# Attention scores from two float32r parts, two heads side by side in the rows of the array

## The chip, the cores and the metric

The kernel runs on one core of one Trainium2 chip. The metric is device time in microseconds, as the median of several executions. The trace is of one further execution, taken with the hardware profiler.

## The reference, cut to what matters

Two transformer layers run over x (2 sequences of 1024 tokens, 256 channels, 16 heads of 16). Layer 0 is conditioned by shift, scale and gate vectors and has an MLP of 1024; layer 1 has attention and two conditioned norms, without an MLP. Both attend in full over 1024 tokens, in float32:

```python
attn = jnp.einsum('bhnd,bhmd->bhnm', q, k) * scale           # layer 0; layer 1 has no scale here
attn = jnp.where(mask[:, None, :, :], attn, -1000000000.0)   # layer 0 only
attn = jax.nn.softmax(attn, axis=-1)
out = jnp.einsum('bhnm,bhmd->bhnd', attn, v)
```

So there are 2 layers x 2 sequences x 16 heads score matrices of 1024 x 1024, each with an inner size of 16.

## The kernel before, in words

**Units, items, steps.** A unit is one layer of one sequence (UNITS = 4). A unit has 4 groups of HG = 4 heads, and each group is worked in 2 halves of QW = 512 queries: 8 items a unit. An item has KT = 8 steps, one for each 128 keys. That makes 256 steps. `schedule` (L57) writes one list of events by hand; every engine walks the same list and takes its own events, so each engine's order is fixed.

**Scores twice.** The scores are computed twice. Once with the queries in the rows of the result (`smax`, L543 and L550 on TensorE), so that VectorE can take a row maximum out of PSUM (`smax`, L877 and L881). This runs LEAD = 13 steps ahead. Once with the keys in the rows (`st`, L560 and L568), where the maximum is subtracted inside the matmul, so that ScalarE only takes an exponential (`st`, L685 and L692). Each step has 4 of each, a head apiece, all with 512 columns moving. Then `pv` (L571 and L583) multiplies the exponentials of the step before with the values, 4 heads in 4 column strips of the array, in float32.

**Three bf16 parts.** TensorE takes bf16 here, so q and k are split into three bf16 parts each (`split`, L853 on VectorE for two of them, L1039 on GpSimd for the other 30): four linked instructions. The parts go through DRAM (`store_parts`, L417) and come back as 6 blocks of 16 rows, BLOCKS = (3, 2, 1): all pairs of parts that matter, one pair a row block, so that one matmul sums them. Row 96 carries the mask, rows 97 to 99 the three parts of the negated maximum. `load_group` (L429) issues this for each group of heads, 9 DMAs and 3 more where the mask is new, into one of SLOTS = 3 buffers `qs`, `ks`; the rows of ones in `ks` are filled once by GpSimd. The maxima of an item go VectorE (`neg`) to GpSimd (`neg`, 4 instructions) to TensorE (`mrow_`, a transpose of 48 columns, L557) to ScalarE (L683) to three DMAs (`put_max`, L464) into rows 97 to 99 of `qs`.

**Buffers.** Scores and all side results share 7 PSUM banks in turn (`wait_bank`, L371): the filling of a bank waits until its content of seven fillings ago has been taken. An eighth bank, `acc`, belongs to `pv`.

**Side work.** Between the scores of a step and its `pv` the list puts the rest: projections `qk` (L531), `v` (L539) and `proj` (L609), MLP `fc1` (L621) and `fc2` (L631), transposes, norms. A round of the MLP (one `tb`, a quarter of the tokens) is spread over 8 steps: four steps with an `fc1`, one with two `fc2`. There are 8 rounds. The middle steps of many items have no side work; "plain step" below means those. Before the first step come a preamble of 52 maxima and the work of the first projections.

Of the kernel before, what the change touches and what calls it, by code (L numbers as in the profile page):

```python
# [9 lines left out]
F32 = mybir.dt.float32  # L10
BF16 = mybir.dt.bfloat16
# [28 lines left out]
BLOCKS = (3, 2, 1)  # L40
ROW_MASK = sum(BLOCKS) * HD
ROW_MAX = ROW_MASK + 1
ROWS = ROW_MAX + 3
# [13 lines left out]
def schedule():  # L57
# [76 lines left out]
    for u in range(UNITS):  # L134
# [16 lines left out]
        for i in range(ITEMS):  # L151
            for s in range(KT):
# [11 lines left out]
                plan += [st[0], *sm[0], st[1], *sm[1], st[2], *sm[2], st[3], *sm[3], *extra]  # L164
# [43 lines left out]
def build(nc, x, cT, mask, adaT, WgT, WbT, qkvT0, qkvT1, projT0, projT1, fc1T, fc2T, cols, rows, out):  # L208
# [18 lines left out]

    q_parts = nc.dram_tensor("q_parts", (2, 3, QH, C, QW), BF16, kind="Internal").ap()
    k_parts = nc.dram_tensor("k_parts", (2, 3, C, N), BF16, kind="Internal").ap()

    mask_rows = nc.dram_tensor("mask_rows", (3, 2, N), BF16, kind="Internal").ap()

    with ExitStack() as ctx:
# [24 lines left out]
        mpart = sb("mpart", [P, 2, 3, HG * TQ], BF16)  # L258
        mrow = sb("mrow", [3 * HG * TQ, 2, P], BF16)
# [6 lines left out]
        gi = sb("gi", [P, 2, 2, BW])  # L266
        wqkv = [sb(f"wqkv{i}", [P, CC, 3 * C]) for i in range(LAYERS)]
# [26 lines left out]
        mk = otok[:, :, :].rearrange("p t c -> p (t c)").bitcast(BF16)[0:3, 0:2 * N].rearrange("p (s n) -> p s n", s=2)  # L294
# [64 lines left out]
        def loads(u, g):  # L359

            n = u * GROUPS + g
            before = loads(*divmod(n - SLOTS, GROUPS)) if n >= SLOTS else 0
            return before + (QH + 1) * (len(BLOCKS) + (1 if new_mask(u, g) else 0))
# [31 lines left out]
        def _(sp):  # L395
            def load_x(b, th):
                sp.dma_start(xs[:, b * TT + 4 * th:b * TT + 4 * th + 4, :],
                             x[b, th * 512:(th + 1) * 512].rearrange("(t p) c -> p t c", p=P)).then_inc(x_in[b][th], 16)
# [18 lines left out]
            def store_parts(u, j):  # L417
# [9 lines left out]
                sp.dma_start(dst.rearrange("r c n -> c r n"), parts[:, (n - 1) % 2, :, :]).then_inc(stored[(n - 1) % 2], 16)  # L427

            def load_group(u, g):  # L429
# [8 lines left out]
                if n < SLOTS:  # L438
                    sp.wait_ge(ones_done[n], 1)
# [6 lines left out]
                r0 = 0  # L446
                for r, w in enumerate(BLOCKS):

                    for qh in range(QH):
                        q = q_parts[u % 2, r:r + 1, qh, group, :].rearrange("r (d h) n -> d r (h n)", d=HD)  # L450
                        sp.dma_start(qs[s][r0:r0 + w * HD, qh, :, :].rearrange("p h n -> p (h n)"),  # L451
                                     q.to_broadcast([HD, w, HG * QW])).then_inc(loaded[s], 16)
                    k = k_parts[u % 2, 0:w, group, :].rearrange("r (d h) n -> d r (h n)", d=HD)
                    sp.dma_start(ks[s][r0:r0 + w * HD, :, :].rearrange("p h n -> p (h n)"), k).then_inc(loaded[s], 16)
                    r0 += w * HD
                if new_mask(u, g):
                    m = kind(u)
                    for qh in range(QH):
                        sp.dma_start(qs[s][ROW_MASK:ROW_MASK + 1, qh, :, :],
                                     mask_rows[m:m + 1, 0:1, qh * QW:(qh + 1) * QW].to_broadcast([1, HG, QW])).then_inc(loaded[s], 16)  # L460
                    sp.dma_start(ks[s][ROW_MASK:ROW_MASK + 1, :, :],
                                 mask_rows[m:m + 1, 1:2, :].to_broadcast([1, HG, N])).then_inc(loaded[s], 16)

            def put_max(u, i):  # L464
# [29 lines left out]
        def _(pe):  # L494
# [48 lines left out]
            def smax(e):  # L543
                _, u, i, m = e
                n = counts[e]
                h, qt, kh = m // 8, m // 2 % 4, m % 2
# [3 lines left out]
                pe.matmul(wait_bank(pe, e)[:, :], qs[s][0:ROW_MAX, i % 2, h, qt * P:(qt + 1) * P], ks[s][0:ROW_MAX, h, kh * 512:(kh + 1) * 512],  # L550
                          start=True, stop=True).then_inc(mx_full, 1)

            def mrow_(e):
# [80 lines left out]
            pe.wait_ge(identity_done, 2)  # L634
# [11 lines left out]
        def _(act):  # L646
# [494 lines left out]
```

## Time and profile before

| | us |
|---|---|
| median of 3 runs | 1082.79 |
| lowest and highest | 1082.76, 1089.21 |
| span of the profiled execution | 1085.9 |
| TensorE busy, share of the span | 1029.0, 95% |
| VectorE busy | 823.9, 76% |
| ScalarE busy | 659.6, 61% |
| GpSimd busy | 277.1, 26% |

The busy time of an engine is the union of its instructions, modelled ends included. A TensorE matmul of 512 columns shows about 0.38 us, but the next starts 0.22 us later, so starts tell the rate, not durations. PEld is the loading of the stationary operand. An fp32 matmul is recorded as two loads and two matmuls.

### The profile page before, as it was taken

The page shows a single profiled execution, that of the slowest core. Times are in us where ns is not written, and L with a number is a line of the kernel's source. Part 1 is how long each engine was busy: PE and PEld are TensorE (multiplying, and loading weights), DVE is VectorE, ACT ScalarE, POOL GpSimd, SP SyncE. Part 2 cuts the span into 40 slices and gives each one's busy share as a digit, 9 for nine tenths or more (in the row PEclk, how much of TensorE's full clock was granted, in tenths as well). Part 3 has the DMA queues.
Part 4 walks back from the last instruction along what each step waited for, and adds up shares of the span by engine and source line. Part 5 has one row for each costly group of instructions (what it writes and reads, how often), then busy time and mean ns, then how long its engine had stood idle before and what let it go on. Part 6 is the DMA issues. An engine that isn't in the chain of part 4 may idle for free.

```text
span 1085.9 us, 16212 instructions
## 1 busy us (share of the span) xinstructions
PE 1029.0 (95%) x5392; PEld 437.9 (40%) x5392; DVE 823.9 (76%) x1543; ACT 659.6 (61%) x1314; POOL 277.1 (26%) x422
## 2 busy tenths in 40 slices
PE   5787999999999999998899999999998999999995
PEld 3542333333444554553234445554432443323332
DVE  5689888888788666676577976667766889998825
ACT  1012677777567667665566585677555666677782
POOL 6784400000004123115700141223264001100002
PEclk9898999999999999998999999999998999999998
DMA  7525640024120300001723003000017030300001
GB/s 262 132 88 117 145 101 2 1 52 69 27 34 2 59 2 1 1 1 44 157 36 60 1 2 59 2 1 1 15 59 160 2 59 21 65 16 2 1 2 39
DMA packets 31700, 51.56 MB, mean 47 GB/s; under 512 B 6929, under 2 KB 25435, under 8 KB 29954
## 3 DMA queue, kind: packets, MB, share of 16 engines
q1 hardware_dynamic: 30910, 48.81, 20.0%
q10 hardware_dynamic: 708, 1.72, 0.4%
q8 instruction: 43, 0.70, 0.3%
q14 instruction: 39, 0.32, 0.1%
HBM read 35.43 MB, written 14.69 MB: 46 GB/s over the span
## 4 chain that ended last, share of the span: by engine, by line
PE 76%; DVE 8%; POOL 5%; issue 5%; DMA 4%; SPq 2%; ACT 0%; POOLq 0%; DVEq 0%
PE acc L583 20%; PE bank L568 19%; PE bank L550 17%; PE bank L621 5%; PE bank L631 5%; DVE mx L881 4%; PE bank L531 2%; PE bank L539 2%; PE bank L609 2%; DVE xn L839 2%; POOL parts L1050 1%; POOL qf L1048 1%; DMA ks<-mask_rows 1%; PE bank L592 1%; SPq L451 1%
## 5 line engine op out<-in xcount | busy, mean ns | idle before, releaser
L881 DVE TENSOR_REDUCE mx<-bank 128x1 f32<-128x512 f32 x1024 | 636.0, 683 | 139.6 <-PE bank L550 138.2
L692 ACT ACTIVATE prob<-bank 128x512 f32<-128x512 f32 x1024 | 530.1, 605 | 193.5 <-PE bank L568 193.2
L550 PE MATMUL bank<-ks,qs 97*128 97x512 bf16 x1024 | 390.9, 387 | 13.0 <-DMA ks<-mask_rows 9.3
L568 PE MATMUL bank<-qs,ks 100*128 100x512 bf16 x1024 | 388.1, 385 | 3.3 <-DMA qs<-mrow 2.3
L583 PE MATMUL acc<-prob,va 128*17 128x512 f32 x2048 | 272.5, 604 | 0.5 <-ACT prob L692 0.5
L568 PEld LDWEIGHTS bank<-qs,ks 100*128 100x128 bf16 x1024 | 99.4, 98 | 319.9 <-issue 106.8
L550 PEld LDWEIGHTS bank<-ks,qs 97*128 97x128 bf16 x1024 | 101.6, 99 | 114.5 <-DMA ks<-mask_rows 10.0
L1059 POOL TENSOR_SCALAR mpart<-negm 128x16 bf16<-128x16 f32 x32 | 7.0, 217 | 393.7 <-DVE negm L888 393.7
L583 PEld LDWEIGHTS acc<-prob,va 128*17 128x17 f32 x2048 | 34.0, 95 | 83.6 <-ACT prob L692 61.3
L531 PE MATMUL bank<-hT,wqkv 128*128 128x512 f32 x128 | 62.7, 631 | 3.9 <-ACT hT L666 2.8
L1082 POOL TENSOR_SCALAR gi<-gi 128x512 f32<-128x512 f32 x32 | 19.9, 621 | 179.1 <-ACT ge L721 179.1
L699 ACT ACTIVATE oraw<-acc 128x512 f32<-128x512 f32 x32 | 19.2, 599 | 73.5 <-PE acc L583 73.5
L621 PE MATMUL bank<-hT,wfc 128*128 128x256 f32 x256 | 60.9, 380 | 0.6 <-DVE mx L881 0.6
L631 PE MATMUL bank<-wfc,ge 128*128 128x256 f32 x256 | 56.9, 380 | 0.0
L676 ACT ACTIVATE qf<-bank,col 128x512 f32<-128x512 f32 x24 | 16.5, 687 | 64.5 <-PE bank L531 42.4
L621 PEld LDWEIGHTS bank<-hT,wfc 128*128 128x128 f32 x256 | 47.8, 189 | 11.5 <-DVE mx L881 3.4
L631 PEld LDWEIGHTS bank<-wfc,ge 128*128 128x128 f32 x256 | 48.1, 190 | 8.2 <-DVE mx L881 1.7
L720 ACT ACTIVATE gi<-bank,col 128x256 f32<-128x256 f32 x64 | 30.4, 475 | 26.6 <-PE bank L621 26.6
L917 DVE TENSOR_TENSOR tmp<-bank,gate 128x256 f32<-128x256 f32 x32 | 13.4, 420 | 37.2 <-PE bank L631 37.2
L1083 POOL TENSOR_TENSOR gi<-gi,ge 128x512 f32<-128x512 f32 x32 | 40.7, 1273 | 2.7
L531 PEld LDWEIGHTS bank<-hT,wqkv 128*128 128x128 f32 x128 | 25.1, 200 | 31.4 <-issue 27.0
L1048 POOL TENSOR_TENSOR qf<-qf,parts 128x512 f32<-128x512 f32 x30 | 35.1, 1168 | 2.5
(93 smaller groups left out, 688.9 us busy)
## 6 DMA issues: line engine op xcount, KB each, us to landing
q_parts<-parts SPq DMA_DIRECT2D x16, 384.0 KB, 2.5
k_parts<-parts SPq DMA_DIRECT2D x16, 384.0 KB, 2.6
qs<-q_parts SPq DMA_DIRECT2D x32, 192.0 KB
ks<-k_parts SPq DMA_DIRECT2D x16, 384.0 KB
qs<-q_parts SPq DMA_DIRECT2D x32, 128.0 KB
ks<-k_parts SPq DMA_DIRECT2D x16, 256.0 KB
xs<-in_x SPq DMA_DIRECT2D x4, 512.0 KB, 10.8
qs<-q_parts SPq DMA_DIRECT2D x32, 64.0 KB
```

What stands on the lines that cost most here:

```text
L531: mm = pe.matmul(bank_[:, :], wqkv[u // B][:, k, side * C + cc * P:side * C + (cc + 1) * P], hT[:, k, th * 512:(th + 1) * 512], start=(k = ...
L539: mm = pe.matmul(bank_[:, 0:C], hT[:, k, t * P:(t + 1) * P], wqkv[u // B][:, k, 2 * C:3 * C], start=(k == 0), stop=(k == CC - 1))
L550: pe.matmul(wait_bank(pe, e)[:, :], qs[s][0:ROW_MAX, i % 2, h, qt * P:(qt + 1) * P], ks[s][0:ROW_MAX, h, kh * 512:(kh + 1) * 512], start=T ...
L568: pe.matmul(wait_bank(pe, e)[:, :], ks[sl][0:ROWS, h, s * P:(s + 1) * P], qs[sl][0:ROWS, i % 2, h, :], start=True, stop=True).then_inc(st_ ...
L583: mm = pe.matmul(acc[h * CW:h * CW + VW, :], va[:, s, (i // 2) * HG + h, :], prob[:, (n - 1) % 2, h, :], start=(s == 0), stop=(s == KT - 1 ...
L621: mm = pe.matmul(bank_[:, f * BW:(f + 1) * BW], wfc1[:, k, c0:c0 + P], hT[:, k, tb * BW:(tb + 1) * BW], start=(k == 0), stop=(k == CC - 1))
L631: mm = pe.matmul(bank_[:, 0:C], ge[:, f, t * P:(t + 1) * P], wfc2[:, f, :], start=(f == 0), stop=(f == FC - 1))
L692: act.activation(prob[:, step % 2, h, :], bank_of(e)[:, :], ACT.Exp).then_inc(exp_done, 1)
L720: act.activation(gi[:, (n - 1) % 2, k, :], bank_[:, k * BW:(k + 1) * BW], ACT.Square, bias=b_)
L881: dve.tensor_reduce(mx[:, item(u, i) % 2, m // 2, m % 2:m % 2 + 1], bank_of(e)[:, :], AX.X, ALU.max).then_inc(mx_out, 1)
L1048: link(pool.tensor_tensor(f, f, parts[:, k, 0, :], ALU.subtract))
L1083: pool.tensor_tensor(g, g, ge[:, 2 * f2:2 * f2 + 2, :], ALU.mult).then_inc(cube_done, 1)
```

## The change

Scores are taken from two float32r parts of q and of k in place of three bf16 parts: BLOCKS = (2, 1), 48 rows of products, one of the mask, two of the maximum: 51 rows. That fits in 64, so the buffers hold two heads on top of each other: two heads of a group in rows 0 to 63, the other two in rows 64 to 127, and each matmul reads one half of the rows. The list puts the two heads of a pair next to each other. A split is two instructions in place of four. The transpose of the maxima is of 64 float32 columns. Bytes of a group in DRAM and SBUF stay equal (half the heads a row, twice the bytes); DMA issues grow from 9 to 12 a group, from 3 to 6 for a new mask, from 3 to 4 for the maxima. The vector `vq` moves into `gi`, and the bf16 identity goes.

```diff
-BLOCKS = (3, 2, 1)
+HALF = 64
+PARTS = 2
+BLOCKS = (2, 1)
 ROW_MASK = sum(BLOCKS) * HD
 ROW_MAX = ROW_MASK + 1
-ROWS = ROW_MAX + 3
+ROWS = ROW_MAX + PARTS
+ROW_ONES = 32
+TILES = P // HALF
+PAIRS = HG // TILES
...
-                plan += [st[0], *sm[0], st[1], *sm[1], st[2], *sm[2], st[3], *sm[3], *extra]
+                plan += [st[0], st[1], *sm[0], *sm[1], st[2], st[3], *sm[2], *sm[3], *extra]
...
-        parts = sb("parts", [P, 2, 3, 512], BF16)
-        qs = [sb(f"qs{i}", [P, QH, HG, QW], BF16) for i in range(SLOTS)]
-        ks = [sb(f"ks{i}", [P, HG, N], BF16) for i in range(SLOTS)]
+        parts = sb("parts", [P, 2, PARTS, 512], F32R)
+        qs = [sb(f"qs{i}", [P, QH, PAIRS, QW], F32R) for i in range(SLOTS)]
+        ks = [sb(f"ks{i}", [P, PAIRS, N], F32R) for i in range(SLOTS)]
...
-                for part in range(3):
-                    sp.dma_start(qs[s][ROW_MAX + part:ROW_MAX + part + 1, qh, :, :].rearrange("o h q -> o (h q)"),
-                                 mrow[part * HG * TQ:(part + 1) * HG * TQ, k, :]).then_inc(mrow_in[k], 16)
+                for n in range(TILES * PARTS):
+                    row_ = n // PARTS * HALF + ROW_MAX + n % PARTS
+                    sp.dma_start(qd[s][row_:row_ + 1, qh, :, :].rearrange("o h q -> o (h q)"),
+                                 mrow[n * PAIRS * TQ:(n + 1) * PAIRS * TQ, k, :]).then_inc(mrow_in[k], 16)
...
-                h, qt, kh = m // 8, m // 2 % 4, m % 2
+                h, qt, kh, tile = m // 16, m // 4 % 4, m // 2 % 2, m % 2
+                rows_ = slice(tile * HALF, tile * HALF + ROW_MAX)
...
-                pe.matmul(wait_bank(pe, e)[:, :], qs[s][0:ROW_MAX, i % 2, h, qt * P:(qt + 1) * P], ks[s][0:ROW_MAX, h, kh * 512:(kh + 1) * 512],
+                pe.matmul(wait_bank(pe, e)[:, :], qs[s][rows_, i % 2, h, qt * P:(qt + 1) * P], ks[s][rows_, h, kh * 512:(kh + 1) * 512],
...
-                pe.matmul(bank_[0:3 * HG * TQ, 0:P], mpart[:, k, :, :].rearrange("p r c -> p (r c)"), idb[:, :],
+                pe.matmul(bank_[0:PARTS * HG * TQ, 0:P], mpart[:, k, :, :, :].rearrange("p t r c -> p (t r c)").bitcast(F32), idf[:, :],
...
+                h, tile = n4 // TILES, n4 % TILES
+                rows_ = slice(tile * HALF, tile * HALF + ROWS)
...
-                pe.matmul(wait_bank(pe, e)[:, :], ks[sl][0:ROWS, h, s * P:(s + 1) * P], qs[sl][0:ROWS, i % 2, h, :],
+                pe.matmul(wait_bank(pe, e)[:, :], ks[sl][rows_, h, s * P:(s + 1) * P], qs[sl][rows_, i % 2, h, :],
...
                 link(pool.tensor_scalar(parts[:, k, 0, :], f, 1.0, 0.0, ALU.mult, ALU.add))
-                link(pool.tensor_tensor(f, f, parts[:, k, 0, :], ALU.subtract))
-                link(pool.tensor_scalar(parts[:, k, 1, :], f, 1.0, 0.0, ALU.mult, ALU.add))
-                pool.tensor_tensor(parts[:, k, 2, :], f, parts[:, k, 1, :], ALU.subtract).then_inc(parts_done[k], 1)
+                pool.tensor_tensor(parts[:, k, 1, :], f, parts[:, k, 0, :], ALU.subtract).then_inc(parts_done[k], 1)
```

## Rows read from the trace of the kernel before

**Rows 1.** The page: engines, busy us (share of the span) xinstructions.
```profile
PE 1029.0 (95%) x5392; PEld 437.9 (40%) x5392; DVE 823.9 (76%) x1543; ACT 659.6 (61%) x1314; POOL 277.1 (26%) x422
```

**Rows 2.** Groups by line: names, shapes xcount | busy us, mean ns | idle before, releasers.
```profile
L881 DVE TENSOR_REDUCE mx<-bank 128x1 f32<-128x512 f32 x1024 | 636.0, 683 | 139.6 <-PE bank L550 138.2
L692 ACT ACTIVATE prob<-bank 128x512 f32<-128x512 f32 x1024 | 530.1, 605 | 193.5 <-PE bank L568 193.2
```

**Rows 3.** Timeline of a plain step: start us, us, engine line operation, tiles, shapes, xcount.
```profile
167.15 0.39 PE L568 MATMUL bank<-qs,ks 100*128 100x512 bf16 x1
167.16 0.10 PEld L550 LDWEIGHTS bank<-ks,qs 97*128 97x128 bf16 x1
167.38 0.38 PE L550 MATMUL bank<-ks,qs 97*128 97x512 bf16 x1
...
167.58 2.06 ACT L692 ACTIVATE prob<-bank 128x512 f32<-128x512 f32 x4 [0.77 <-PE bank L568]
...
167.79 2.49 DVE L881 TENSOR_REDUCE mx<-bank 128x1 f32<-128x512 f32 x4 [0.35 <-PE bank L550]
...
168.69 0.38 PE L550 MATMUL bank<-ks,qs 97*128 97x512 bf16 x1
...
169.00 1.05 PE L583 MATMUL acc<-prob,va 128*17 128x512 f32 x8
...
169.98 0.39 PE L568 MATMUL bank<-qs,ks 100*128 100x512 bf16 x1
```

**Rows 4.** Windows, one for each kind of stretch: length, busy us of each engine, clock, DMA.
```profile
51.80:104.10 52.30, 43.67 (x133) 19.36 (x133) 47.29 (x78) 10.01 (x17) 36.86 (x44) 0.84 0.35 101
104.10:131.40 27.30, 27.22 (x152) 10.23 (x151) 24.22 (x45) 17.57 (x36) 10.14 (x18) 1.00 0.56 107
131.40:267.80 136.40, 136.40 (x783) 42.36 (x786) 120.98 (x207) 100.09 (x200) 6.82 (x27) 1.00 0.27 56
267.80:301.50 33.70, 33.70 (x189) 14.48 (x189) 26.84 (x49) 20.05 (x41) 0.85 (x4) 1.00 0.20 36
301.50:337.80 36.30, 35.41 (x198) 17.33 (x197) 32.58 (x73) 21.43 (x42) 6.43 (x12) 1.00 0.08 13
337.80:484.40 146.60, 145.68 (x777) 76.09 (x776) 99.75 (x182) 100.86 (x215) 38.10 (x54) 1.00 0.07 12
484.40:554.20 69.80, 63.05 (x291) 21.78 (x290) 44.38 (x78) 39.18 (x73) 36.67 (x50) 0.93 0.41 92
...
883.30:960.00 76.70, 75.37 (x421) 27.05 (x421) 71.04 (x139) 51.01 (x101) 11.28 (x24) 1.00 0.16 36
960.00:1034.00 74.00, 74.00 (x422) 23.20 (x421) 66.70 (x118) 54.03 (x108) 2.54 (x12) 1.00 0.01 1
```

**Rows 5.** Timeline: stationary loads of 128 float32 columns, 2 columns moving.
```profile
43.65 2.17 PEld L504 LDWEIGHTS bank<-cs,ge 128*128 128x128 f32 x16
```

**Rows 6.** Timeline: eight float32 matmuls of 512 columns, and what follows them.
```profile
35.09 3.60 PE L531 MATMUL bank<-hT,wqkv 128*128 128x512 f32 x8
...
38.52 3.62 PE L539 MATMUL bank<-wqkv,hT 128*128 128x256 f32 x16
```

**Rows 7.** Groups by line: the two instructions of a GpSimd split that go.
```profile
L1048 POOL TENSOR_TENSOR qf<-qf,parts 128x512 f32<-128x512 f32 x30 | 35.1, 1168 | 2.5
L1049 POOL TENSOR_SCALAR parts<-qf 128x512 bf16<-128x512 f32 x30 | 18.9, 631 | 2.6
```

**Rows 8.** Timeline of the DMA queue: the loading of one group, its last issue.
```profile
536.24 1.24 SPq L451 DMA_DIRECT2D qs<-q_parts  x2
...
543.25 0.55 SPq L461 DMA_DIRECT2D ks<-mask_rows  x1
```

**Rows 9.** Windows: where the clock fell, the last steps, and a block of `fc2`.
```profile
88.00:96.00 8.00, 5.40 (x14) 1.80 (x14) 8.00 (x14) 0.27 (x1) 6.10 (x10) 0.59 0.21 72
1036.00:1048.00 12.00, 12.00 (x75) 2.75 (x73) 0.00 (x0) 12.00 (x26) 0.76 (x4) 1.00 0.01 2
...
363.80:371.00 7.20, 7.20 (x38) 6.07 (x40) 2.62 (x5) 0.81 (x2) 0.00 (x0) 1.00 1.06 170
```

More of the change, by code:

```diff
@@ L10 @@
 F32 = mybir.dt.float32
+F32R = mybir.dt.float32r
 BF16 = mybir.dt.bfloat16
@@ L257, in build @@
         negm = sb("negm", [P, 2, HG * TQ])
-        mpart = sb("mpart", [P, 2, 3, HG * TQ], BF16)
-        mrow = sb("mrow", [3 * HG * TQ, 2, P], BF16)
+        mpart = sb("mpart", [P, 2, TILES, PARTS, PAIRS * TQ], F32R)
+        mrow = sb("mrow", [PARTS * HG * TQ, 2, P])
         oraw = sb("oraw", [P, 2, QW])
@@ L362, in loads @@
             before = loads(*divmod(n - SLOTS, GROUPS)) if n >= SLOTS else 0
-            return before + (QH + 1) * (len(BLOCKS) + (1 if new_mask(u, g) else 0))
+            return before + TILES * (QH + 1) * (len(BLOCKS) + (1 if new_mask(u, g) else 0))
         def item(u, i):
@@ L395, in _ @@
         def _(sp):
+            qd = [q[:, :, :, :].bitcast(F32) for q in qs]
+            kd = [k[:, :, :].bitcast(F32) for k in ks]
             def load_x(b, th):
@@ L438, in load_group @@
                 if n < SLOTS:
-                    sp.wait_ge(ones_done[n], 1)
+                    sp.wait_ge(ones_done[n], TILES)
                 if n >= SLOTS:
@@ L445, in load_group @@
                 group = slice(g * HG * HD, (g + 1) * HG * HD)
[L446 to L462, printed above, removed]
+                for tile in range(TILES):
+                    r0 = tile * HALF
+                    for part, w in enumerate(BLOCKS):
+                        for qh in range(QH):
+                            q = q_parts[u % 2, part:part + 1, qh, group, :].rearrange("r (d t h) n -> t d r (h n)", d=HD, t=TILES)[tile]
+                            sp.dma_start(qd[s][r0:r0 + w * HD, qh, :, :].rearrange("p h n -> p (h n)"),
+                                         q.to_broadcast([HD, w, PAIRS * QW])).then_inc(loaded[s], 16)
+                        k = k_parts[u % 2, 0:w, group, :].rearrange("r (d t h) n -> t d r (h n)", d=HD, t=TILES)[tile]
+                        sp.dma_start(kd[s][r0:r0 + w * HD, :, :].rearrange("p h n -> p (h n)"), k).then_inc(loaded[s], 16)
+                        r0 += w * HD
+                    if new_mask(u, g):
+                        m = kind(u)
+                        for qh in range(QH):
+                            sp.dma_start(qd[s][r0:r0 + 1, qh, :, :],
+                                         mask_rows[m:m + 1, 0:1, qh * QW:(qh + 1) * QW].to_broadcast([1, PAIRS, QW])).then_inc(loaded[s], 16)
+                        sp.dma_start(kd[s][r0:r0 + 1, :, :],
+                                     mask_rows[m:m + 1, 1:2, :].to_broadcast([1, PAIRS, N])).then_inc(loaded[s], 16)
@@ L681, in mrow_ @@
                 if k >= 2:
-                    act.wait_ge(mrow_in[k % 2], 48 * (k // 2))
-                act.activation(mrow[:, k % 2, :], bank_[0:3 * HG * TQ, 0:P], ACT.Identity).then_inc(job_act, 1)
+                    act.wait_ge(mrow_in[k % 2], 16 * TILES * PARTS * (k // 2))
+                act.activation(mrow[:, k % 2, :], bank_[0:PARTS * HG * TQ, 0:P], ACT.Identity).then_inc(job_act, 1)
             def st(e):
-                _, u, i, s, h = e
+                _, u, i, s, n4 = e
+                h = n4 % TILES * PAIRS + n4 // TILES
                 n = counts[e]
@@ L880, in smax @@
                 dve.wait_ge(mx_full, n)
-                dve.tensor_reduce(mx[:, item(u, i) % 2, m // 2, m % 2:m % 2 + 1], bank_of(e)[:, :], AX.X, ALU.max).then_inc(mx_out, 1)
+                h, qt, kh = m % 2 * PAIRS + m // 16, m // 4 % 4, m // 2 % 2
+                dve.tensor_reduce(mx[:, item(u, i) % 2, h * TQ + qt, kh:kh + 1], bank_of(e)[:, :], AX.X, ALU.max).then_inc(mx_out, 1)
             def neg(e):
@@ L1000, in _, with fill @@
             pool.wait_ge(mask_filled, 2)
-            pool.memset(ks[0][ROW_MASK:ROWS, :, :], 1.0).then_inc(ones_done[0], 1)
-            pool.wait_ge(ones_done[0], 1)
+            def fill(s):
+                for tile in range(TILES):
+                    pool.memset(ks[s][tile * HALF + ROW_ONES:(tile + 1) * HALF, :, :].bitcast(F32), 1.0).then_inc(ones_done[s], 1)
+                    pool.wait_ge(ones_done[s], tile + 1)
+            fill(0)
             def ones(s):
```

39 lines of the change are left out of this document (15 added, 24 removed).

## The prediction

> **What bounds the kernel now.** I read the page first [rows 1]: TensorE is busy for 95% of the span, VectorE for 76%, the others far less. A busy TensorE need not be a working one, so the timeline of a plain step comes next [rows 3]. A step repeats every 2.83 us (167.15 to 169.98). Its eight score matmuls start 0.22 us apart: from 167.15 to 168.69 are seven starts, so 0.22 each and 1.76 us for eight. Then `pv` holds the array from 169.00 to 169.98, 0.98 us. Nothing else stands in those 2.83 us. In the same step VectorE works 2.49 us on four maxima and ScalarE 2.06 us on four exponentials. So TensorE is the bound of a plain step, but VectorE is only 12% behind it. Over the whole kernel the reductions of L881 alone are 636.0 us, and the exponentials 530.1 [rows 2]. The windows then show who has slack in which stretch [rows 4]. From 131.4 to 267.8, nearly all plain steps, TensorE has 136.4 of 136.4 us and VectorE 121.0. Where MLP rounds run (337.8 to 484.4) TensorE is full, and VectorE and ScalarE have 100 of 147 each. Where projections of the next unit are split (484.4 to 554.2) TensorE idles for 6.7 us. In the preamble (51.8 to 104.1) VectorE has 47.3 of 52.3 and TensorE 43.7.
>
> What the reader is to see: TensorE can give back at most what brings it down to VectorE in plain steps, and more only where side work keeps TensorE long.
>
> **The change, part by part.**
>
> *Score matmuls.* Before: 1.76 us a step. After: four pairs. The trace has no float32r matmul and no two halves of rows, so I bound a pair from both sides.
> - Below: both halves stream at the pace of bf16 and side by side, and loads hide: 0.22 us.
> - Above: float32r streams as float32 does. Eight float32 records take 3.43 us (35.09 to 38.52), 0.43 each, and a matmul is two records, so 0.86 us a matmul [rows 6]; side by side a pair is 0.86, one after another 1.72.
> - Between them lies the load of the stationary operand. In bf16 it is 0.10 us. A load of 128 float32 columns, with next to nothing moving behind it, comes every 2.17 / 16 = 0.136 us [rows 5]. If loads of a pair go one after the other, a pair can't be faster than 0.27.
>
> That strips of the array work side by side is shown for columns: the eight records of `pv` would be 8 x 0.43 = 3.4 us in a row, and they take 0.98 [rows 3]. For the pace I choose that of bf16: if float32r kept all bits of float32, the change would not have to split its factors in two, and I take a reduced product as one pass. That is an inference, and the rivals price its failure. I take 0.26 us a pair, nearest to the two loads in a row: 1.04 a step in place of 1.76, 0.72 less, of which I count 0.70 because the last load before `pv` has less to hide behind. A plain step is then 2.13 us on TensorE, against 2.49 on VectorE.
>
> *New order of the list.* Two `st`, two `smax` in place of one each. With seven banks a maximum waits for the bank filled seven turns before, which is two reductions back. VectorE has more than 1 us of queued work then, and ScalarE 0.4 us of slack a step. I cost it at nothing; if the cover is gone it shows as VectorE waits of a few tenths a step.
>
> *Splits.* Two linked instructions go, 1.17 + 0.63 = 1.8 us each on GpSimd [rows 7]. They matter only where GpSimd is in the way: in the preamble, and around 484 to 554 and 774 to 838, where it has 36.7 us of work [rows 4] and TensorE waits for the loads behind it.
>
> *DMA.* A group's bytes stay. Issues go from 12 to 18 where the mask is new; 12 take 7.6 us (536.24 to 543.80) [rows 8], so 18 take 11.4. Three such loads are near a path: the first, and those of the third and fourth unit. This gives back 3.8 us of what the splits gain. Other loads come long before their use. The fourth DMA of a maximum (0.6 us) is hidden by LAG and LEAD: four steps, 10 us, lie between.
>
> *Transpose of maxima.* float32 now, two records, some 0.13 us more, 32 times: 4 us at most. I count the 4.
>
> **The sum**, stretch by stretch [rows 4]; where VectorE is next, its busy time plus about 1% is the new length.
> - Preamble: VectorE 47.3 of 52.3, GpSimd ahead of it faster, DMA issues against it: -4.
> - 104.1 to 131.4, VectorE 24.2: -2.
> - 131.4 to 267.8, VectorE 121.0, so 122: -14.
> - 267.8 to 301.5, nine steps with a `v` each: TensorE 33.7 - 9 x 0.70 = 27.4, VectorE 26.8. Two nearly equal engines don't mesh fully, 28.7: -5. Two more such stretches, of 10 and 13 steps (554.2 to 590.8, 837.6 to 883.3): -5.5 and -6.5.
> - 301.5 to 337.8, VectorE 32.6, so 33.3: -3. The same once more in the third unit: -3.
> - MLP rounds, 337.8 to 484.4: in four blocks of two `fc2` (363.8 to 371.0 is one [rows 9]) the others have nearly nothing to do, 4 x 7 = 28 us that stay. The other 118.6 us hold 32 steps: TensorE 118.6 - 22.4 = 96, ScalarE 98, VectorE about 93. Three engines so close, in one fixed order, won't all be full: 102. So 130 in place of 146.6: -16.5. The same in the third unit: -16.5.
> - 484.4 to 554.2, 17 steps: TensorE 63.1 - 11.9 = 51.2, plus eight plain steps at 0.36 more for VectorE, plus 3.3 left of the idle time: 57.4: -12. Its twin from 773.7, 15 steps: -11.
> - 883.3 to 960, VectorE 71.0, so 73.2: -3.5. 960 to 1034, VectorE 66.7, so 67.5: -6.5.
> - After 1036 ScalarE is full, 12.0 of 12.0 [rows 9]: 0.
>
> Together -109, with the 4 of the transposes -105. The profiled execution took 1085.9, so 980.9. The median of the runs is 3.1 lower than that execution, so I forecast **978 us**.
>
> **The rivals.**
> 1. *Loads don't hide within a half.* The trace speaks against it: the load of L550 starts 10 ns after the matmul of L568 on the same rows [rows 3]. That was one full-height bf16 tile after another. If each half must finish before its next load, a pair costs 0.22 + 0.136 = 0.35. Plain steps are then a tie (2.49), and some 110 steps with side work lose 0.36 each: 978 + 40 = 1018. The Trainium skill, page "TensorE: Matmul & The Clock Gate", Part 3, "The mechanism", has loads overlapping running matmuls only when the row group differs; by that rule this rival holds, and the row above disagrees with it.
> 2. *The clock falls.* From 88 to 96 VectorE alone set the pace, TensorE had only maxima to do, and the granted clock was 0.59 in mean, so at 1.2 of 2.4 GHz for most of it [rows 9]. In a new plain step TensorE works 2.13 of 2.5 us, far from that stretch, and in all stretches with `pv` the clock was 1.00 or near [rows 4]. If it fell, a step would take 2 x (1.04 + 0.85) + 0.24 = 4.0 us instead of 2.6. A third of 110 plain steps: +52, 1030.
> 3. *A pair costs what two matmuls cost now*, 0.44: half pace side by side, or full pace one after another. TensorE stays the bound and only splits and idle time bring something, about 11 us: 1072. For it: no row shows two row halves at work. Against it: column strips do [rows 3].
> 4. *The other side: one after another, each waiting for its float32 load.* Place: every L550 and L568. Price: the load of 0.136 and its turnaround can't hide when the halves alternate, I put 0.26 a matmul, 0.52 a pair: 256 x 4 x (0.52 - 0.44) = +82, less 11: 1154. It decides from 0.46 a pair on, where 1024 x 0.02 passes the 11 us gained elsewhere by 1% of the time.
> 5. *float32r streams like float32*, 0.86 a pair side by side: 256 x 4 x (0.86 - 0.44) = +430, less 11: about 1502. Against it: what I said on splitting. For it: the type has 4 bytes, and the only 4-byte matmuls here run at that pace [rows 6].
>
> **How the numbers follow.** Forecast 0.58; rival 1 0.08; rival 2 0.09; rival 3 0.09; rival 4 0.09; rival 5 0.05; 0.02 for what I don't see. The forecast's own range is 955 (pair 0.22, 110 steps gaining 0.16 more, better meshing) to 1010 (pair 0.32 or looser meshing). It and rivals 1 and 2 hold 0.75, so the range reaches over rival 3: 955 to 1075. A measurement of this kernel can tell about 1% from no change, that is 1072 and 1094. Faster: forecast, rivals 1 and 2, a third of rival 3: 0.78. Same: the rest of rival 3 and crumbs: 0.08. Slower: 0.14.
>
> **What would show each step.** In the timeline of a plain step the two starts of a pair should stand some hundredths apart and pairs about 0.26; L550 and L568 should have one record a matmul. VectorE should have 97% or more of a window of plain steps, and an item of eight should last about 20.8 us, not 23.2. The waits of L881 for L550 (138.2 us [rows 2]) should shrink to side-work steps. MLP rounds should last about 32.5 us instead of 36.7. TensorE's idle time at the third unit's first load should shrink. The clock should stay at 1.00 from 104 on. I am wrong if pairs stand 0.44 or more apart, if the clock row shows dips in plain steps, or if VectorE waits there although TensorE is ahead.

## The result, and the profile after

The changed kernel takes 1045.76 us in the median of 4 runs (1042.25 to 1048.1), the kernel before 1082.87: a ratio of 0.964, 95% interval 0.9609 to 0.9671. It is faster, as forecast, but by 37 us and not by 105. The forecast was 978; the time lies in the range of 955 to 1075 only because that reached over to rival 3, which did not happen either. The profiled execution spans 1046.0 us, so the traces differ by 39.9 us.

The page of the changed kernel, engines and one group by line:

```profile
PE 998.3 (95%) x5424; PEld 475.2 (45%) x5424; DVE 809.6 (77%) x1539; ACT 657.4 (63%) x1314; POOL 213.9 (20%) x300
...
L896 DVE TENSOR_REDUCE mx<-bank 128x1 f32<-128x512 f32 x1024 | 633.9, 682 | 115.5 <-PE bank L564 106.6
```

Against [rows 1] and [rows 2], TensorE is as "busy" as before, 95%, and VectorE's maxima still wait 107 us for it (138 before). VectorE did not become the bound of the kernel.

**A plain step** came near the forecast. Its timeline:

```profile
162.30 0.50 PE L583 MATMUL bank<-qs,ks 51*128 51x512 f32 x2
...
162.64 0.40 PE L564 MATMUL bank<-ks,qs 49*128 49x512 f32 x2
...
162.83 2.06 ACT L708 ACTIVATE prob<-bank 128x512 f32<-128x512 f32 x4 [0.53 <-PE bank L583]
162.87 0.41 PE L583 MATMUL bank<-qs,ks 51*128 51x512 f32 x2
...
163.10 0.88 PE L564 MATMUL bank<-ks,qs 49*128 49x512 f32 x2
163.48 0.18 PEld L564 LDWEIGHTS bank<-ks,qs 49*128 49x128 f32 x1 [0.28 <-ACT prob L708]
163.91 0.13 PEld L598 LDWEIGHTS acc<-prob,va 128*17 128x17 f32 x8 [0.24 <-ACT prob L708]
...
164.89 0.50 PE L583 MATMUL bank<-qs,ks 51*128 51x512 f32 x2
```

Each line of a score (L583 or L564) with "x2" holds a pair. Pairs start at 162.30, 162.64, 162.87 and 163.10: 0.34, then 0.23 apart, with one record a matmul. So float32r streams at the pace of bf16 and the two halves run side by side. But the last pair is not one: its second matmul has its load at 163.48, after an idle time of 0.28 us that ended with ACT prob. That exponential is the first of the same step: ScalarE began at 162.83 and an exponential takes 0.60, so it ended near 163.43. From there the step is a chain: last maximum 163.48, `pv` 163.91, next step 164.89. 2.59 us in place of 2.83 [rows 3], where the forecast had 2.49.

**A step with a `v`** gained nothing. First the kernel before, then the changed one:

```profile
287.11 1.05 PE L583 MATMUL acc<-prob,va 128*17 128x512 f32 x8
288.10 0.39 PE L568 MATMUL bank<-qs,ks 100*128 100x512 bf16 x1
...
289.85 1.03 PE L539 MATMUL bank<-wqkv,hT 128*128 128x256 f32 x4
290.81 0.62 PE L583 MATMUL acc<-prob,va 128*17 128x512 f32 x4
```
```profile
279.27 1.05 PE L598 MATMUL acc<-prob,va 128*17 128x512 f32 x8
...
280.26 0.50 PE L583 MATMUL bank<-qs,ks 51*128 51x512 f32 x2
...
281.07 0.86 PE L564 MATMUL bank<-ks,qs 49*128 49x512 f32 x2
...
281.44 0.18 PEld L564 LDWEIGHTS bank<-ks,qs 49*128 49x128 f32 x1 [0.32 <-ACT prob L708]
281.93 0.73 PEld L552 LDWEIGHTS bank<-wqkv,hT 128*128 128x128 f32 x4 [0.31 <-ACT prob L708]
281.93 1.13 PE L552 MATMUL bank<-wqkv,hT 128*128 128x256 f32 x4
...
282.99 0.62 PE L598 MATMUL acc<-prob,va 128*17 128x512 f32 x4
```

From `pv` to `pv` the step before takes 3.70 us (287.11 to 290.81): 1.75 from the first score to `v`, 0.96 from `v` to `pv`. After: 3.72 (279.27 to 282.99), with 1.67 and 1.06. The fourth pair was ready to finish at 281.07; its second matmul waited 0.37 us for the step's first exponential, and `v` started 0.49 after that.

**The stretches.** Windows of the changed kernel, cut at the same `pv` as those of [rows 4]:

```profile
99.30:128.90 29.60, 29.48 (x152) 12.46 (x150) 24.54 (x46) 17.39 (x35) 9.05 (x15) 0.86 0.32 63
128.90:256.10 127.20, 126.85 (x785) 49.99 (x784) 120.34 (x206) 99.53 (x199) 4.98 (x16) 1.00 0.27 66
256.10:290.10 34.00, 33.74 (x191) 15.46 (x194) 27.25 (x49) 20.58 (x42) 0.43 (x2) 1.00 0.16 38
290.10:325.50 35.40, 34.78 (x199) 18.33 (x198) 32.36 (x73) 21.24 (x42) 6.01 (x10) 1.00 0.06 12
325.50:471.60 146.10, 144.19 (x785) 80.75 (x788) 99.68 (x183) 100.83 (x215) 36.41 (x46) 1.00 0.07 12
471.60:529.50 57.90, 56.18 (x297) 22.56 (x300) 41.03 (x78) 38.33 (x73) 22.55 (x30) 1.00 0.48 129
529.50:569.90 40.40, 38.91 (x203) 17.86 (x202) 29.57 (x53) 22.57 (x45) 0.42 (x2) 0.92 0.10 26
```

| stretch before | before | after | change | forecast |
|---|---|---|---|---|
| to the first `pv` | 104.1 | 99.3 | -4.8 | -4 |
| 104.1 to 131.4 | 27.3 | 29.6 | +2.3 | -2 |
| 131.4 to 267.8, plain | 136.4 | 127.2 | -9.2 | -14 |
| 267.8 to 301.5, with `v` | 33.7 | 34.0 | +0.3 | -5 |
| 301.5 to 337.8 | 36.3 | 35.4 | -0.9 | -3 |
| 337.8 to 484.4, MLP | 146.6 | 146.1 | -0.5 | -16.5 |
| 484.4 to 554.2, splits | 69.8 | 57.9 | -11.9 | -12 |
| 554.2 to 590.8, with `v` | 36.6 | 40.4 | +3.8 | -5.5 |

The MLP rounds, the largest term that failed, hardly moved. The stretch with splits came out as forecast, but for another reason (e7 below). The rest of the steps, 590.8 to 1066.6 before, takes 456.7 us in place of 475.8; 11.5 of these 19.1 lie in the second stretch with splits (773.7 to 837.6, 63.9 against 52.4).

### The profile page after: what moved, and what is told of

It reads as the page before. It is cut to its first block, busy times and chain, and to the rows that moved or that the text cites. A ratio compares the mean times of both kernels' runs of the same rounds, so it can differ in the third digit from the quotient of the medians.

```text
span 1046.0 us, 16257 instructions
## 1 busy us (share of the span) xinstructions
PE 998.3 (95%) x5424; PEld 475.2 (45%) x5424; DVE 809.6 (77%) x1539; ACT 657.4 (63%) x1314; POOL 213.9 (20%) x300
## 4 chain that ended last, share of the span: by engine, by line
PE 67%; DVE 12%; issue 7%; ACT 5%; POOL 4%; SPq 3%; DMA 2%; POOLq 0%; ACTq 0%; DVEq 0%
PE acc L598 16%; PE bank L564 16%; PE bank L583 10%; DVE mx L896 8%; PE bank L636 6%; PE bank L646 5%; PE bank L544 4%; PE bank L552 3%; ACT prob L708 2%; POOL gi L1095 2%; PE bank L624 1%; PE bank L607 1%; SPq L463 1%; ACT ge L737 1%; DVE xn L855 1%
## 5 line engine op out<-in xcount | busy, mean ns | idle before, releaser
L896 DVE TENSOR_REDUCE mx<-bank 128x1 f32<-128x512 f32 x1024 | 633.9, 682 | 115.5 <-PE bank L564 106.6
L564 PE MATMUL bank<-ks,qs 49*128 49x512 f32 x1024 | 321.7, 440 | 15.2 <-DMA ks<-mask_rows 6.5
L598 PE MATMUL acc<-prob,va 128*17 128x512 f32 x2048 | 277.9, 603 | 2.4 <-ACT prob L708 2.4
L583 PE MATMUL bank<-qs,ks 51*128 51x512 f32 x1024 | 238.8, 452 | 1.8 <-DMA qs<-mrow 1.3
L583 PEld LDWEIGHTS bank<-qs,ks 51*128 51x128 f32 x1024 | 104.6, 187 | 237.6 <-ACT prob L708 77.7
L564 PEld LDWEIGHTS bank<-ks,qs 49*128 49x128 f32 x1024 | 140.4, 188 | 139.3 <-ACT prob L708 71.0
L1073 POOL TENSOR_SCALAR mpart<-negm 128x16 fp32r<-128x16 f32 x32 | 6.8, 213 | 392.8 <-DVE negm L903 392.8
L598 PEld LDWEIGHTS acc<-prob,va 128*17 128x17 f32 x2048 | 39.6, 95 | 64.3 <-ACT prob L708 39.6
L636 PE MATMUL bank<-hT,wfc 128*128 128x256 f32 x256 | 63.8, 392 | 0.0
L691 ACT ACTIVATE qf<-bank,col 128x512 f32<-128x512 f32 x24 | 16.5, 687 | 58.3 <-PE bank L544 50.2
L1064 POOL TENSOR_TENSOR parts<-qf,parts 128x512 fp32r<-128x512 f32 x30 | 38.5, 1283 | 2.5
```

The costliest lines, as they stand in the source:

```text
L564: pe.matmul(wait_bank(pe, e)[:, :], qs[s][rows_, i % 2, h, qt * P:(qt + 1) * P], ks[s][rows_, h, kh * 512:(kh + 1) * 512], start=True, sto ...
L583: pe.matmul(wait_bank(pe, e)[:, :], ks[sl][rows_, h, s * P:(s + 1) * P], qs[sl][rows_, i % 2, h, :], start=True, stop=True).then_inc(st_fu ...
L598: mm = pe.matmul(acc[h * CW:h * CW + VW, :], va[:, s, (i // 2) * HG + h, :], prob[:, (n - 1) % 2, h, :], start=(s == 0), stop=(s == KT - 1 ...
L636: mm = pe.matmul(bank_[:, f * BW:(f + 1) * BW], wfc1[:, k, c0:c0 + P], hT[:, k, tb * BW:(tb + 1) * BW], start=(k == 0), stop=(k == CC - 1))
L896: dve.tensor_reduce(mx[:, item(u, i) % 2, h * TQ + qt, kh:kh + 1], bank_of(e)[:, :], AX.X, ALU.max).then_inc(mx_out, 1)
L1064: pool.tensor_tensor(parts[:, k, 1, :], f, parts[:, k, 0, :], ALU.subtract).then_inc(parts_done[k], 1)
```

## The experiments

The theory from these traces: **the ring of seven banks**. A step fills eight banks one after another, so the eighth fill takes the bank of the first. With pairs at 0.23 us all eight would be begun within 0.9 us, but the first bank is only freed 0.53 (until the exponential starts) plus 0.60 us (the exponential) after it was begun. Rivals: TensorE is truly full in steps with side work, or a cost of another kind sits at the change between 64-row tiles and other work.

**e2, six banks.**
```diff
-BANKS = 7
+BANKS = 6
```


> The changed kernel with 6 banks in the ring in place of 7. Theory (ring): the last two maxima now wait for the first two exponentials of their own step, about 0.5 us later each step, 256 steps: 1140 to 1180 us. Rival (TensorE truly full): the ring has slack, 1045 to 1060 us.

Measured: 1144.14 us, ratio 1.0548 (1.049 to 1.0605). A plain step of it:
```profile
174.44 0.50 PE L583 MATMUL bank<-qs,ks 51*128 51x512 f32 x2
...
175.63 0.18 PEld L564 LDWEIGHTS bank<-ks,qs 49*128 49x128 f32 x1 [0.65 <-ACT prob L708]
...
176.12 0.18 PEld L564 LDWEIGHTS bank<-ks,qs 49*128 49x128 f32 x1 [0.31 <-ACT prob L708]
```
The last two maxima now follow the first two exponentials, 0.49 apart, and the step lasts 3.09 us (174.44 to 177.53), 0.50 more. One bank less costs 98 us. A plain step pays the whole distance between two exponentials, so its ring of seven had no slack left.

**e3, exponentials over half the columns.**
```diff
-                act.activation(prob[:, step % 2, h, :], bank_of(e)[:, :], ACT.Exp).then_inc(exp_done, 1)
+                w = QW if step < 2 else QW // 2
+                act.activation(prob[:, step % 2, h, 0:w], bank_of(e)[:, 0:w], ACT.Exp).then_inc(exp_done, 1)
```


> The changed kernel with exponentials over 256 of the 512 columns from the third step on (the other half of the probabilities is left stale), so an exponential is some 0.2 to 0.25 us shorter. Theory (ring through ScalarE): the wait of the last maximum and of the side results behind it shrinks by one to two times that, plain steps end at VectorE's 2.5 us: 1000 to 1020 us. Rival (TensorE truly full, or VectorE the bound): 1040 to 1046 us.

Measured: 1007.75 us, ratio 0.929 (0.9246 to 0.9335), 38 us less than the changed kernel though ScalarE was idle for a third of that one. ScalarE's busy time as such was not the bound. That fits a wait for its first result of a step. The plain steps of e3 last 2.38 us (181.70 to 184.08), less than VectorE's 2.49, which was to be the floor; the window of the same steps as 131.4 to 267.8 before:
```profile
127.70:247.00 119.30, 117.99 (x785) 45.44 (x784) 117.71 (x206) 60.73 (x199) 5.47 (x17) 1.00 0.30 71
```
Here VectorE is busy for 99%. Its queued maxima start 0.60 apart, 2.39 for four; the 2.49 of [rows 3] has the tail of the last one in it.

**e1, `pv` in front of the last pair.**
```diff
-                plan += [st[0], st[1], *sm[0], *sm[1], st[2], st[3], *sm[2], *sm[3], *extra]
+                plan += [st[0], st[1], *sm[0], *sm[1], st[2], st[3]]
...
+                plan += [*sm[2], *sm[3], *extra]
```


> The changed kernel, with pv put between the third and the last pair of scores of a step in place of behind all of them. Theory (ring of banks): a step fills 8 banks, there are 7, so the last maximum needs the bank of the step's first st and waits for its exponential; pv in front of it covers that wait. Then a plain step falls from 2.59 us to VectorE's 2.5, a step with a v from 3.72 to about 3.1, and the whole from 1046 to 980 to 1000 us. Rival (TensorE is truly full in steps with side work, from slower float32 loads or drains between kinds of tiles): the order changes nothing, 1040 to 1050 us.

Measured: 1057.78 us, ratio 0.9745 (0.9712 to 0.9777). A miss: slower by 12 us. In a step without side work (143.08 to 145.76, 2.68 us in place of 2.59) the second of the last `st` pair now waits 0.51 us for VectorE. I had moved `pv` and thought that broke the row of eight fills. It only turned it: between two `pv` there are still eight, and the eighth now waits for a maximum, 0.68 us, in place of an exponential, 0.6. ```profile
142.65 0.18 PEld L584 LDWEIGHTS bank<-qs,ks 51*128 51x128 f32 x1 [0.51 <-DVE mx L897]
143.08 0.13 PEld L599 LDWEIGHTS acc<-prob,va 128*17 128x17 f32 x8 [0.25 <-issue]
```
The total mixes two signs, though. Counted from first score to first score, the 18 steps whose only side work is a `v` take 3.37 us in the mean in place of 3.74. That is the 0.37 us of wait, which `pv` does cover there. The 112 steps without side work take 2.71 in place of 2.62, 10.5 us in all, and the 16 with `fc1` alone 5.11 in place of 4.58, 8.4 us in all. Why the latter lose was not followed up.

**e4, the old order in the list.**
```diff
-                plan += [st[0], st[1], *sm[0], *sm[1], st[2], st[3], *sm[2], *sm[3], *extra]
+                plan += [st[0], *sm[0], st[1], *sm[1], st[2], *sm[2], st[3], *sm[3], *extra]
```


> The changed kernel with the order of the list of before: st, smax, st, smax. The halves then still alternate, one step later (a maximum of the lower half beside an st of the upper). Theory (ring): the second bank of a step now is freed by VectorE, not by the second exponential, so side results wait less; the last maximum still waits for the first exponential: 1020 to 1045 us. Rival (the pairing in the list is what makes two matmuls run side by side): score matmuls start 0.22 apart again, 1075 us or more.

Measured: 1052.66 us, ratio 0.9697 (0.9659 to 0.9734). That is outside both expectations. Its interval overlaps that of the changed kernel, though its median is 7 us higher: the pairing in the list is not what makes two matmuls run side by side, and side results gained nothing from a bank that VectorE frees.

**e5, side work between the fourth and the fifth score.**
```diff
-                plan += [st[0], st[1], *sm[0], *sm[1], st[2], st[3], *sm[2], *sm[3], *extra]
+                plan += [st[0], st[1], *sm[0], *sm[1], *extra, st[2], st[3], *sm[2], *sm[3]]
```


> The changed kernel with the side work of a step put between the first four and the last four score matmuls, in place of behind all eight; pv stays at the end. Theory (ring: eight fills in a row, the last waits for the first one's exponential, and a side result for the second one's): where a step has side work on TensorE of 0.5 us or more, it now covers the wait. A step with a v falls from 3.72 to 3.0 to 3.2 us, an MLP round by 2 to 4 us, plain steps stay at 2.59: 985 to 1010 us. Rival (a cost of TensorE itself in steps with side work): 1040 to 1050 us, a step with a v stays at 3.7.

Measured: 1035.72 us, ratio 0.9556 (0.9542 to 0.9571). It is the fastest of the versions that compute the full result, 10 us ahead of the changed kernel, but 26 us short of the theory's range. One step with a `v`:
```profile
275.92 0.50 PE L564 MATMUL bank<-ks,qs 49*128 49x512 f32 x2 [0.19 <-DVE va L888]
276.35 0.73 PEld L552 LDWEIGHTS bank<-wqkv,hT 128*128 128x128 f32 x4 [0.24 <-issue]
...
277.41 0.19 PEld L583 LDWEIGHTS bank<-qs,ks 51*128 51x128 f32 x2 [0.33 <-DVE mx L896]
...
278.07 0.13 PEld L598 LDWEIGHTS acc<-prob,va 128*17 128x17 f32 x8 [0.36 <-issue]
...
279.26 0.42 DVE L888 TENSOR_TENSOR va<-bank,row 128x256 f32<-128x256 f32 x1 [1.01 <-PE acc L598]
```
No score waits for an exponential in this step. In its place: `v` starts 0.43 after the first of the maxima, and 1.06 us pass from there to the next score, though its four records of 256 columns start 0.22 apart, 0.86 for four. Then VectorE waits 1.01 us, because the values it would overwrite are still read by the `pv` that now comes later, and the maxima behind it in VectorE's order wait with it. The step lasts 3.81 (278.07 to 281.88). In a step with `proj` the move wins: 4.23 (292.60 to 296.83) against 4.59 in the changed kernel (293.73 to 298.32). The four MLP rounds take 142.6 us (323.0 to 465.6), 3.5 less. So the ring is real, but it is not the whole of the missing gain. The next runs look for a second cost, in going from 64-row tiles to other work.

**e8, the same move in the kernel before.** The edit is that of e5, in bf16.


> The kernel before with the same move of the side work as in e5. Theory (ring): eight bf16 fills take 1.75 us, longer than a bank needs, so the ring does not bind and the move gives nothing: 1078 to 1088 us. Rival (the move helps for another reason, such as side results reaching VectorE and ScalarE earlier): 1070 us or less.

Measured: 1089.26 us, ratio 1.0039 (1.0016 to 1.0061), 4 us slower and 1 us over the range. The first bank is back 0.43 + 0.60 = 1.03 us after its filling began, and the eighth filling begins at 1.54 [rows 3]: there the ring does not bind. Its MLP rounds show it plainly, 146.7 us against 146.6. The total hides two other effects. The steps with a `v` lose 4.5 us (33.7 before):
```profile
266.20:304.40 38.20, 36.89 (x186) 13.36 (x185) 25.69 (x48) 21.69 (x41) 0.84 (x4) 1.00 0.19 35
```
The stretch with splits gains 6.9 (62.9 in place of 69.8), with the clock at 1.00 in place of 0.93. In the steps with a `v` VectorE waits 12.1 us for `pv` before it writes `va`, where it waited 6.4. That is in bf16, without any 64-row tile, so this wait is a cost of the move itself.

**e6, all scores on the lower rows; e9, the same over the full height.**
```diff
-                rows_ = slice(tile * HALF, tile * HALF + ROW_MAX)
+                rows_ = slice(0, ROW_MAX)
...
-                rows_ = slice(tile * HALF, tile * HALF + ROWS)
+                rows_ = slice(0, ROWS)
```
That is e6; e9 has `HALF + ROW_MAX` and `HALF + ROWS` there, and three more lines that keep its sums finite.

> The changed kernel with all score matmuls on the lower 64 rows (each head pair computes the lower head twice), so nothing runs side by side. Theory: float32r streams like bf16, so starts are 0.22 apart, eight take 1.75 us, the wait for the first exponential disappears under them; a plain step is then 2.8 to 2.9 us as before, and only the shorter splits are left of the gain: 1055 to 1065 us. Rival (float32r alone gave the gain, or its loads show): starts 0.22 and 1046 us, or starts 0.26 and 1085 us or more.

> As e6 (every score matmul on its own in time), but each reads rows 0 to 112 or 114, so the array isn't set to 64-row tiles. It sums two heads' products; maxima are zeroed and the exponential scaled so that values stay finite; work and order are as in e6. Theory (a switch between 64-row tiles and the 128-row side work drains the array, which before did not happen between scores and side work): a step with a v, 1.09 us longer than a plain step in e6, is 0.87 longer again as in the kernel before; some 150 steps with side work on TensorE gain 0.2 each, 1105 to 1125 us. Rival (no price of the switch): as e6, 1137 to 1149 us.

Measured: e6 1145.79 us, ratio 1.056 (1.0506 to 1.0615); e9 1107.05 us, ratio 1.0198 (1.0146 to 1.025). e6 is far above the theory's range: it had priced float32r like bf16 and no change of tiles. The time of e9 is in its range. A step with a `v` in e6, then in e9:
```profile
307.37 0.72 PE L583 MATMUL bank<-qs,ks 51*128 51x512 f32 x2
...
308.88 0.63 PE L564 MATMUL bank<-ks,qs 49*128 49x512 f32 x2
309.43 1.13 PE L552 MATMUL bank<-wqkv,hT 128*128 128x256 f32 x4
310.49 1.05 PE L598 MATMUL acc<-prob,va 128*17 128x512 f32 x8
```
```profile
296.33 0.73 PE L583 MATMUL bank<-qs,ks 115*128 115x512 f32 x2
...
297.83 0.63 PE L564 MATMUL bank<-ks,qs 113*128 113x512 f32 x2
298.30 1.03 PE L552 MATMUL bank<-wqkv,hT 128*128 128x256 f32 x4
299.26 1.05 PE L598 MATMUL acc<-prob,va 128*17 128x512 f32 x8
```
Both pace their scores alike, 0.47 for two, 0.235 each, and 0.1 more for the first two behind `pv`. From the last pair of scores into `v` it is 0.55 in e6 and 0.47 in e9, and from `v` to `pv` 1.06 and 0.96. The first `v` matmul of e6 accounts for the second difference: its record is 0.48 us long against 0.38, the three behind it start 0.22 apart in both runs, and from the last of them to `pv` it is 0.31 in both. From the last score to the second `v` matmul it is 0.64 and 0.45. So going from 64-row tiles into full-height work costs 0.19 us, all of it on the way in. Leaving full-height work costs 0.09 (0.31 in place of 0.22) whether `pv` comes next, as here and in the kernel before, or a 64-row score, as in e5. The Trainium skill, page "TensorEngine Tiling", "Key Properties", says that changing the tiling mode drains TensorE; the trace agrees, with those 0.19 us.

Measured from `pv` to `pv`, the steps without side work, or with the transpose of maxima alone, take the same in both runs, 2.97 us for a plain one, and 125 of the 128 steps with side work on TensorE take 0.17 us more in e6 in the mean, 21 us in all. That is little more than half of the 39 us between the two medians (37 between the traces). Another 8 us lie in the first three steps, 12.0 us in e9 at a clock of 0.97, and in e6:
```profile
104.60:124.90 20.30, 20.30 (x65) 10.05 (x68) 10.53 (x20) 6.41 (x12) 0.43 (x2) 0.57 0.01 2
```
The remaining 7 lie before the first step and after the last. Side by side is worth about the step from e6 to the changed kernel, 100 us, in which some of this early loss is contained.

**e7, short splits in the kernel before; e11, long splits in the changed one.**
```diff
+                if n > 2:
+                    pool.tensor_tensor(parts[:, k, 1, :], f, parts[:, k, 0, :], ALU.subtract).then_inc(parts_done[k], 1)
+                    return
                 link(pool.tensor_tensor(f, f, parts[:, k, 0, :], ALU.subtract))
```
e11 puts two linked instructions back into `split` of the changed kernel.

> The kernel before with GpSimd's split cut to two instructions from the third call on (the third bf16 part is left stale, the second holds the rest). It shows what the shorter split gives alone. From the steps compared between the two traces, about 20 us of the gain fell where TensorE had waited for splits and the loads behind them: 1058 to 1066 us. Rival (my forecast priced splits and idle time at 11 us): 1072 us.

> The changed kernel with four instructions in each of GpSimd's splits, as before (the two more write a buffer nobody reads). Theory (22 us of the gain are idle time of TensorE behind splits): 1062 to 1072 us. Rival (the faster kernel would have hidden them anyway, or they cost more now that TensorE is faster): 1046 to 1055 us, or more than 1075 us.

Measured: e7 1060.05 us, ratio 0.9778 (0.9763 to 0.9792); e11 1069.07 us, ratio 0.9852 (0.9806 to 0.9898). By the ratios that is 24 us in the kernel before and 23 in the changed one. GpSimd's two instructions, with no part in the scores, make more than half of the whole gain of 37. The stretch with splits of e7:
```profile
478.00:537.20 59.20, 58.53 (x291) 20.64 (x290) 41.39 (x78) 38.50 (x73) 22.44 (x34) 1.00 0.48 108
```
It is 10.6 us shorter than in the kernel before, with the old scores; the changed kernel is 11.9 shorter. TensorE's idle time there went from 6.8 to 0.7 us, and the clock from 0.93 to 1.00.

**e10, side work inside only where e5 gained.** The condition picks steps with proj, fc1, fc2, qk, opT, oT or rows and without v or mrow.


> The changed kernel with the side work between the fourth and fifth score matmul only in steps with proj, fc1, fc2, qk, opT, oT or rows and without v or mrow; else behind all eight, as in the change. Theory (ring of banks against drains, read kind by kind from e5 and the changed kernel: 0.3 us less in steps with proj, 0.35 in steps with fc1, fc2, qk, more in those with v, mrow or tanh alone): 1022 to 1032 us. Rival (gains and losses of e5 belong together, since a step's delay is made up in the next): 1033 to 1046 us.

Measured: 1037.01 us, ratio 0.9557 (0.9515 to 0.9599), the same as e5 and in the rival's range. The rival holds in large part: gains in one kind of step are partly paid in others. Against the changed kernel the 67 steps with such side work take 316.4 us in place of 329.1, and the 99 without any take 264.5 in place of 256.1.

**e12, one load later in the list.** In the changed kernel the clock column shows 0.92 for 529.5 to 569.9, and a score there is late. The DMA queue, the instruction that made the maxima's rows, and TensorE:
```profile
504.53 1.25 SPq L463 DMA_DIRECT2D qs<-q_parts  x2
...
527.36 0.54 SPq L473 DMA_DIRECT2D ks<-mask_rows  x1
527.94 2.68 SPq L483 DMA_DIRECT2D qs<-mrow  x4
```
```profile
L698 ACT ACTIVATE mrow<-bank x1: 261/261/261, 522.2 to 522.2; 32x128 f32<-32x128 f32 x1
```
```profile
531.81 0.50 PE L583 MATMUL bank<-qs,ks 51*128 51x512 f32 x2 [1.30 <-DMA qs<-mrow]
```
```profile
533.00:540.00 7.00, 7.00 (x30) 3.96 (x33) 4.55 (x8) 4.07 (x8) 0.00 (x0) 0.58 0.01 2
```
The rows were ready at 522.5, but the queue was issuing two groups of 18 DMAs until 527.9. TensorE stood still for 1.3 us, and afterwards the granted clock was 0.58 in mean for 7 us, so at 1.2 GHz for most of it.
```diff
-                if (i, s) == (6, 1) and not last:
+                if (i, s) == (6, 5) and not last:
                     plan.append(("load", u + 1, 1))
```


> The changed kernel with the load of the second group of the next unit put four steps later in the list, behind the maxima's DMAs of that item in place of ahead of them. Theory (in the changed kernel 36 DMA issues of two groups, 23 us, keep the DMA queue from a maximum that was ready at 522; TensorE then waits to 531.8 and the clock falls from 534 to 541): the wait and the fall go, the stretch from 529.5 to 569.9 shrinks from 40.4 to 36 or 37 us, 1040 to 1043 us. Rival (that fall of the clock comes by itself, or another wait takes its place): 1044 to 1048 us.

Measured: 1042.34 us, ratio 0.9615 (0.9602 to 0.9628). The window of the same steps:
```profile
528.80:565.30 36.50, 36.25 (x203) 16.42 (x202) 29.69 (x53) 22.57 (x46) 0.43 (x2) 1.00 0.26 56
```
The clock stays at 1.00, and the stretch that took 40.4 us takes 36.5, as expected. In e11, where slower splits pull the two loads apart, it takes 36.4. The ratio's interval overlaps that of the changed kernel, so the medians alone do not prove the 3.4 us in the total; the stretch shows them.

## Why the prediction was wrong

The sign was right, the size was not: 37 us in place of 105. Point by point:

- **The pair at 0.26 us** was right, and a bit dear: 0.23, and 0.34 for the first of a step. Loads hide within a half, so rival 1 fell. e6 shows the alternative: one after another in the same rows, 0.235 a matmul. Rivals 3 to 5 fell as well. The Trainium skill, page "TensorE: Matmul & The Clock Gate", Part 3, "The mechanism", says that a load overlaps running matmuls only when its row group differs, though it also lets a load into the background weight buffer go ahead. By the first of these e6's loads would wait for the matmuls of their rows; with a load of 0.19 us and starts 0.235 apart, the trace disagrees with it.
- **"New order of the list", of which it says "I cost it at nothing",** is the step that failed. It said a maximum waits for a bank "two reductions back". With eight fills in a step and seven banks, the last maximum takes the bank of the same step's first `st`. In the kernel before, that bank was freed 0.43 + 0.60 = 1.03 us after the first score began, and the last score came at 1.54 [rows 3]: covered by 0.5 us. In the changed kernel it is freed after 1.13, and the last pair is due at 0.80. Rows for this were at hand, and I compared engines' sums instead. In a step with a `v` the wait is 0.37 us, and e1, which covers it, gives just that back; e2 and e3 move it up and down. The Trainium skill, "TensorEngine Tiling", "Gotcha 1: PSUM Pressure", says that row tiling increases the pressure on PSUM. In the changed kernel one bank less costs 98 us (e2); no run takes a bank from the kernel before for comparison.
- **0.70 us a step in steps with side work** was the largest mis-sized term, 17 us with `v` and 33 in MLP rounds. Measured in a step with a `v`: 0.02 more. Of the 0.70, the wait of the last maximum took 0.37, the change of tiles 0.19 (e6 against e9), and most of the rest is the slower start behind `pv`, 0.34 for the first pair where 0.23 was usual. The prediction has no term for a change of tile shape: scores and side work had shared the full height before, and no longer do. For MLP rounds the parts are not separated so well: the move of e5 gives back 3.5 us of four rounds, and e6 takes 3.7 more than e9 there (156.3 and 152.6).
- **Plain steps** came near: 2.59 in place of 2.49, by the same chain through the first exponential. 9.2 of 14 us came. The floor was mis-sized too: VectorE's four maxima allow 2.39 (e3), so the chain costs 0.20 a step and not 0.10.
- **Splits and idle time** were too cheap: 11 us net, measured 24 and 23 (e7, e11). That the stretch at 484.4 came out at -11.9 against -12 is luck: e7 brings 10.6 of it with the old scores, from idle time and the clock, where the prediction gave most of it to the scores. It also counted 17 steps there and 15 in the twin from 773.7; the trace has 15 and 13. And VectorE has 99.75 - 4 x 2.62 = 89 us of work in the other part of the MLP rounds, not 93. Neither slip turns the result.
- **The maxima's DMAs "hidden by LAG and LEAD"** failed once. The prediction looks at their distance in steps, not at what stands ahead of them in the DMA queue (e12).
- **Rival 2, the clock,** came true in small, and not in plain steps: at the end of the preamble. Such a fall stands in the kernel before as well, from 88 to 96 [rows 9]. In the changed kernel it lasts longer. The clock is 0.50 from 88 to 96, where VectorE is busy for 8.00 of 8.00 us, and the fall reaches into the first steps:
```profile
96.00:104.00 8.00, 8.00 (x29) 3.97 (x29) 6.52 (x12) 5.21 (x10) 0.00 (x0) 0.50 0.49 101
104.00:112.00 8.00, 8.00 (x39) 3.20 (x37) 5.29 (x12) 2.60 (x6) 0.42 (x2) 0.79 0.00 1
```
The first step took 6.0 us in place of 3.7, which is how 27.3 us became 29.6. In plain steps the clock stayed at 1.00.

Left open: no run has eight banks in the ring, since `acc` needs the eighth; e3 shortens the whole of ScalarE's work, so it does not separate the first exponential from the others; and the loss of e1 in steps with `fc1` is not explained.

## What to carry to other kernels

Before a stage is made faster, work out for each buffer ring how long one buffer is away (fill, queue, take) and compare it with the time in which the ring comes round after the change; sums of busy time don't show it. Work that shares the array's shape with its neighbours today may stop doing so: count each place where the tile shape will change. Take an engine's floor from the starts of its queued instructions, not from the length of their union. Compare two versions stretch by stretch, as a total near zero can hide a gain and a loss (e1, e8). And test the humble part of a change alone: here two GpSimd instructions brought 23 of the 37 us.

## What the runs showed of the hardware

- A float32r matmul of 512 columns follows another on the same rows after 0.235 us (e6), bf16 after 0.22 [rows 3], at full clock; on two halves of the rows two take 0.23 together. A float32r load shows 0.19 us, a bf16 one 0.10, and both hide.
- From 64-row tiles into full-height work TensorE loses 0.19 us (e6 against e9). Out of full-height work it loses 0.09, into the column strips of `pv` as into 64-row tiles (e9, e5).
- Queued maxima over 128 x 512 start 0.60 us apart on VectorE, though each shows 0.68.
- The clock fell to 1.2 GHz after TensorE had waited 1.3 us for a DMA in the changed kernel, and while it was paced by VectorE in the preamble. It did not fall in plain steps, nor in that stretch once the wait was gone (e12).
